# Turning scores and probabilities with VectorE's 32x32 block transposes, in a two-layer attention kernel

**Trace summary.** The page is one execution under the profiler, slowest core; times in us unless marked ns, Lnnn a source line. Parts: engine busy times, 40 slices in busy tenths (PEclk is TensorE's granted clock), DMA queues, the critical chain, the costliest instruction groups (busy, mean ns, idle before and its releaser), DMA issues.

```text
span 1280.0 us, 17536 instructions
## 1 busy us (share of the span) xinstructions
PE 1180.1 (92%) x6248; PEld 944.5 (74%) x6248; DVE 747.5 (58%) x1822; ACT 428.9 (34%) x758; POOL 405.3 (32%) x255
## 2 busy tenths in 40 slices
PE   6999999999999999999999999999999999995404
PEld 5788888888888888787778888888888888875101
DVE  6433333333333333576876666666666666687998
ACT  5633333333333332423232213232323221247204
POOL 4622222222213030432372525252525253410002
PEclk9999999999999999999999999999999999998757
DMA  9120202020202020100220202020101100000001
GB/s 287 35 83 1 82 0 82 0 82 0 82 0 75 7 74 1 47 21 1 82 74 9 74 9 74 8 74 8 63 19 33 49 4 31 2 1 1 0 0 66
DMA packets 45236, 52.56 MB, mean 41 GB/s; under 512 B 7568, under 2 KB 24592, under 8 KB 45200
## 3 DMA queue, kind: packets, MB, share of 16 engines
q1 hardware_dynamic: 44240, 51.02, 12.2%
q0 software_dynamic: 384, 1.05, 0.5%
q10 hardware_dynamic: 576, 0.02, 0.0%
HBM read 49.99 MB, written 2.10 MB: 41 GB/s over the span
## 4 chain that ended last, share of the span: by engine, by line
PE 83%; DVE 12%; ACT 2%; issue 1%; DMA 1%; SPq 0%; DVEq 0%; POOL 0%; ACTq 0%
PE ring L388 23%; PE ring L390 22%; PE ring L389 22%; PE scores L474 4%; PE ring L569 4%; DVE rot L1473 2%; DVE rot L1469 2%; PE scores L484 2%; PE scores L498 2%; DVE rot L1471 2%; PE ring L506 1%; DMA wq_raw<-in_wq 1%; PE scores L407 1%; DVE z_lo L1179 1%; DVE ring L1514 0%
## 5 line engine op out<-in xcount | busy, mean ns | idle before, releaser
L388 PE MATMUL ring<-z_hi,wq_hi 128*128 128x512 f32 x512 | 202.5, 396 | 2.5 <-DVE z_lo L1179 2.5
L388 PE MATMUL ring<-wo_hi,o_hi 128*128 128x512 f32 x512 | 203.4, 397 | 0.1
L390 PE MATMUL ring<-wo_hi,o_lo 128*128 128x512 f32 x512 | 199.8, 390 | 0.0
L390 PE MATMUL ring<-z_hi,wq_lo 128*128 128x512 f32 x512 | 199.6, 390 | 0.0
L389 PE MATMUL ring<-z_lo,wq_hi 128*128 128x512 f32 x512 | 199.5, 390 | 0.0
L389 PE MATMUL ring<-wo_lo,o_hi 128*128 128x512 f32 x512 | 199.5, 390 | 0.0
L1200 DVE TENSOR_TENSOR x<-ring,x 128x512 f32<-128x512 f32 x128 | 88.3, 690 | 186.9 <-PE ring L390 186.8
L1056 POOL TENSOR_TENSOR probs<-probs,row_inv_sb 128x512 f32<-128x512 f32 x64 | 65.5, 1044 | 326.9 <-DVE row_inv_sb L1230 326.9
L852 ACT ACTIVATE o_hi<-ring 128x512 fp32r<-128x512 f32 x128 | 68.0, 601 | 250.2 <-PE ring L569 250.2
L1247 DVE TENSOR_TENSOR probs_t_lo<-scores,probs_t_hi 128x512 fp32r<-128x512 f32 x64 | 41.2, 687 | 166.8 <-ACT probs_t_hi L826 166.4
L388 PEld LDWEIGHTS ring<-z_hi,wq_hi 128*128 128x128 f32 x512 | 96.2, 188 | 21.9 <-DVE z_lo L1179 2.7
(11 more groups left out here) (260 smaller groups left out, 2120.8 us busy)
## 6 DMA issues: line engine op xcount, KB each, us to landing
wq_raw<-in_wq SPq DMA_DIRECT2D x16, 1024.0 KB, 7.1
wo_raw<-in_wo SPq DMA_DIRECT2D x16, 1024.0 KB, 5.4
wk_raw<-in_wkv SPq DMA_DIRECT2D x8, 256.0 KB, 6.4
wv_raw<-in_wkv SPq DMA_DIRECT2D x8, 256.0 KB, 2.7
wk_raw<-in_wk SPq DMA_DIRECT2D x8, 256.0 KB, 7.3
wv_raw<-in_wv SPq DMA_DIRECT2D x8, 256.0 KB, 2.8
out_x<-x SPq DMA_DIRECT2D x8, 256.0 KB, 2.2
rot<-in_ctx_t SPq DMA_DIRECT2D x4, 256.0 KB, 5.9
```

The source lines that it names most:

```text
L388: pe.matmul(dst, hi_a[c], hi_b[c], start=(c == 0), stop=False)
L390: last = pe.matmul(dst, lo_a[c], hi_b[c], start=False, stop=stop and c == n - 1)
```

**Starting point.**

| | before |
|---|---|
| time, median of 3 | 1283.73 us (1283.58 to 1283.99) |
| profiled execution: own time / span | 1281.85 / 1280.0 us |
| busy TensorE / its weight loads | 1180.1 us (92%) / 944.5 us (74%) |
| busy VectorE | 747.5 us (58%) |
| busy ScalarE / GpSimd | 428.9 us (34%) / 405.3 us (32%) |
| granted TensorE clock, mean | 0.969 of full |
| chain that ended last, share by engine | PE 83%, DVE 12%, ACT 2% |
| DMA | 52.56 MB, mean 41 GB/s |

**Computes.**

```python
q = q * cos + _rotate_half(q) * sin
k = k * cos + _rotate_half(k) * sin
...
scores = jnp.einsum('bhqd,bhkd->bhqk', q, k) / jnp.sqrt(jnp.float32(D))
scores = jnp.where(mask == 0, jnp.float32(-1000000000.0), scores)
attn = jax.nn.softmax(scores, axis=-1)
x = jnp.einsum('bhqk,bhkd->bhqd', attn, v)
x = x.transpose(0, 2, 1, 3).reshape(nb, q_len, H * D)
return x @ Wo
```

**Patch.** Scores are made in four column groups (32 keys each, one sequence to each group), and lie as 32 keys x (key half, head, query). VectorE transposes them in 32x32 blocks from PSUM to SBUF; the softmax then runs over the key halves and the 32 keys of a block, all on SBUF. After the normalisation VectorE transposes the probabilities in blocks from SBUF to PSUM, from where their hi and lo parts are taken. The products with the values run in four row groups of 32 keys, two key halves being summed in PSUM. ScalarE's two copies of the scores and all 16 transposes on TensorE in a step are gone. The order of VectorE's work in a step, some waits of TensorE and the loading of the mask follow the new layout.

```diff
@@ TensorE: scores
-                    for d in range(2):
-                        for b in (2 * d, 2 * d + 1):
-                            for odd in range(2):
-                                seq = 2 * b + odd
-                                mm = pe.matmul(scores[S * odd:S * odd + S, d, (b % 2) * GH * S:(b % 2 + 1) * GH * S],
-                                               k[:, seq * S:seq * S + S], q_by_seq[:, seq].rearrange("p h s -> p (h s)"),
-                                               start=True, stop=True)
-                        mm.then_inc(a["scores_t_ready"], 1)
-                def turn_scores():
-                    pe.wait_ge(a["scores_t_out"], s * 2 + 2)
-                    for hp in range(2):
-                        for b in range(PAIRS):
-                            mm = pe.transpose(scores[:, hp, tok(b)], scores_t[:, b, hp * P:(hp + 1) * P], ident[:])
+                    for f in range(2):
+                        for kh in range(2):
+                            for i in range(QUADS):
+                                seq = QUADS * f + i
+                                at = seq * S + kh * BLK
+                                mm = pe.matmul(scores[quad(i), f, kh * GH * S:(kh + 1) * GH * S], k[:, at:at + BLK],
+                                               q_by_seq[:, seq].rearrange("p h s -> p (h s)"), start=True, stop=True)
                         mm.then_inc(a["scores_ready"], 1)
...
-                def turn_probs():
-                    for hp in range(2):
-                        pe.wait_ge(a["probs_ready"], s * 2 + hp + 1)
-                        for b in range(PAIRS):
-                            mm = pe.transpose(scores[:, hp, tok(b)],
-                                              probs[:, hp, 2 * b:2 * b + 2, :].rearrange("p b k -> p (b k)"), ident[:])
-                        mm.then_inc(a["pt_ready"], 1)
...
@@ TensorE: probabilities x values
-                for d in range(2):
-                    if d and not first:
-                        pe.wait_ge(a["o_added"], s * 4 - 4 + 2)
-                    for b in (2 * d, 2 * d + 1):
...
-                            for odd in range(2):
-                                rows = slice(S * odd, S * odd + S)
-                                mm = pe.matmul(bank(h, 11 + 2 * d + odd)[:, cols], v[rows, b, :], probs_t[rows, b, :],
-                                               start=start, stop=stop)
-                                if stop and b % 2:
+                for f in range(2):
+                    pe.wait_ge(a["pt_split"], s * 2 + f + 1)
+                    for v, probs_t, start, stop in ((v_hi, probs_t_hi, True, False), (v_hi, probs_t_lo, False, False),
+                                                    (v_lo, probs_t_hi, False, True)):
+                        for kh in range(2):
+                            for i in range(QUADS):
+                                mm = pe.matmul(bank(h, 11 + i)[:, f * GH * S:(f + 1) * GH * S], v[quad(i), kh, f, :],
+                                               probs_t[quad(i), f, kh, :], start=start and kh == 0, stop=stop and kh == 1)
+                                if f and stop and kh:
                                     mm.then_inc(a["pv_ready"], 1)
...
@@ ScalarE
-                for d in range(2):
-                    act.wait_ge(a["scores_t_ready"], s * 2 + d + 1)
-                    act.activation(scores_t[:, 2 * d:2 * d + 2, :].rearrange("p b n -> p (b n)"), scores[:, d, :], ACT.Copy)\
-                        .then_inc(a["scores_t_out"], 1)
...
@@ VectorE, step
+                for f in range(2):
+                    dve.wait_ge(a["scores_ready"], s * 2 + f + 1)
+                    dve.transpose(probs[:, f], scores[:, f, :]).then_inc(a["scores_turned"], 1)
...
+                def turn_probs():
+                    for f in range(2):
+                        dve.wait_ge(a["probs_ready"], s * 2 + f + 1)
+                        dve.transpose(scores[:, f, :], probs[:, f]).then_inc(a["pt_ready"], 1)
...
                 if first:
                     values_low()
+                turn_some((0, 1))
...
+                turn_probs()
+                turn_some((2,))
...
+                probs_t_low()
+                turn_some((3, 4))
                 if not first:
                     values_low()
```

More of the change, by code:

```diff
@@ L33 @@
 PAIRS = HB // 2
+QUADS, BLK = 4, 32
+ROWS = GH * S // BLK
 EXPERTS, RANK = 8, 16
@@ L205, in half, with qk_order @@
             return slice(h * HALF, (h + 1) * HALF)
+        def qk_order(first, layer):
+            if not first:
+                return tuple(range(GH + 1))
+            return (GH,) + tuple(range(GH)) if layer else tuple(range(GH))
         def qk_done(a):
             return a["qk_out"] if layer_of(a) else a["qk_read"]
-        probs_flat = probs[:].rearrange("p a b k -> p (a b k)")
+        probs_flat = probs[:].rearrange("p a n -> p (a n)")
         bias_rows = (bo_row[:], probs_flat[:, 0:D])
         gate_wide_sb = probs_flat[:, D:].rearrange("p (t n) -> p t n", n=P)
-        scores_t = probs_flat.rearrange("p (b n) -> p b n", b=PAIRS)
         q_by_seq = q[:].rearrange("p a n -> p (a n)").rearrange("p (b h s) -> p b h s", b=HB, h=GH)
@@ L221, in by_seq, with quad, by_row, row_view @@
             return ap.rearrange("p (b s) -> p b s", s=S)
[L223 to L233, removed]
+        def quad(i):
+            return slice(i * BLK, (i + 1) * BLK)
+        def by_row(ap):
+            return ap.rearrange("p (a n r) -> p a n r", a=2, r=BLK)
+        def row_view(ap):
+            return ap.rearrange("p (a n r) -> p n a r", a=2, r=BLK)
+        def over_keys(rows):
+            return rows.unsqueeze(1).unsqueeze(3).broadcast_to([P, 2, ROWS, BLK])
+        def in_tokens(ap):
+            return ap.rearrange("p (b a r) -> p b a r", a=2, r=BLK)
+        def in_quads(ap):
+            return ap.rearrange("p (a b r) -> p b a r", a=2, r=BLK)
+        def o_view(o, i):
+            return o[:].rearrange("p h (f i q) -> p i f h q", f=2, i=QUADS)[:, i]
+        def pv_bank(s, i):
+            return bank(s, 11 + i).rearrange("p (f h q) -> p f h q", f=2, h=GH)
         table_rows = rot[:].rearrange("p a n -> p (a n)").rearrange("p (t n) -> p t n", n=2 * P)
@@ L335, in _ @@
             sp.dma_start(bias_rows[0], bo0.partition_broadcast(P)).then_inc(row_in, 16)
-            for i in range(2):
-                sp.dma_start(probs[S * i:S * i + S].bitcast(I32).rearrange("p a b k -> p (a b) k"),
-                             mask.rearrange("b q k -> q b k")).then_inc(mask_in, 16)
+            for i in range(QUADS):
+                for a in range(2):
+                    sp.dma_start(probs[quad(i), 0, :].bitcast(I32).rearrange("p (f a k) -> p a f k", f=B // QUADS, a=2)[:, a],
+                                 mask.rearrange("(f i) (a c) k -> i a c f k", i=QUADS, c=BLK)[i, a]).then_inc(mask_in, 16)
             load_wo(0, 0)
@@ L408, in norm_turn, with project_qk @@
                     last.then_inc(zt_ready, 1)
-            def project_qk(a, h, dst_of, new_set=None, previous=None, prologue=False, keys=True, before_last=None):
+            def project_qk(a, h, dst_of, new_set=None, previous=None, prologue=False, products=range(GH + 1), before_last=None):
                 if new_set is not None and not prologue:
@@ L414, in project_qk @@
                     pe.wait_ge(wq_lo_done, new_set + 1)
-                for i in range(GH):
+                for i in products:
+                    if i == GH:
+                        if before_last is not None:
+                            before_last()
+                        if new_set is not None:
+                            pe.wait_ge(wk_hi_done, new_set + 1)
+                            pe.wait_ge(wk_lo_done, new_set + 1)
+                        if previous is not None:
+                            pe.wait_ge(a["o_split"], previous + GH)
+                        split_product(dst_of(1 + GH), chunks(wk_hi), chunks(wk_lo),
+                                      chunks(ctx_hi, half(h)), chunks(ctx_lo, half(h))).then_inc(a["qk_ready"], 1)
+                        continue
                     if prologue and layer_of(a):
@@ L492, in step @@
                     pe.wait_ge(wv_lo_done, n + 1)
[L493 to L500 removed]
                 def turn_values():
                     pe.wait_ge(a["vt_out"], s + 1)
[L505 removed]
+                    for b in range(HT):
                         mm = pe.transpose(bank(h, 6)[:, tok(b)], v_t[:, tok(b)], ident[:])
@@ L535, in step @@
                     project_qk(a, 1 - h, lambda j: bank(h, j), new_set=(n + 1 if h else None),
[L536 to L539, removed]
+                               previous=(None if first else s * 4 - 4), products=qk_order(first, layer_of(a)))
                 if not first:
@@ L547, in step @@
                         pe.wait_ge(wo_lo_done, n_wo + 1)
-                    pe.wait_ge(a["qk_read"], s * 5 + 5 + GH)
```

(197 more changed lines are left out.)

63 lines of the change are left out of this document (20 added, 43 removed).

**Effect.** Run time went down by 4.2%.

| | before | after |
|---|---|---|
| time, median | 1283.86 us | 1230.45 us (1228.4 to 1231.14) |
| ratio | 1 | 0.958, 95% interval 0.9565 to 0.9598 |
| profiled execution: own time / span | 1281.85 / 1280.0 us | 1230.79 / 1229.0 us |
| busy TensorE / VectorE | 1180.1 / 747.5 us | 1124.8 / 855.4 us |
| busy ScalarE / GpSimd | 428.9 / 405.3 us | 396.6 / 405.7 us |

What follows compares the result with a forecast made beforehand. TensorE was taken to bound the attention steps: 1283.7 us, less 50.6 for the removed transposes, plus 5 for stretched rounds, gives 1238 us, range 1224 to 1270 (faster 0.88, same 0.04, slower 0.08).

Steps and rivals of the forecast that it cites:

- TensorE bounds the attention steps, so what leaves its queue leaves the time: Middle of layer 1: TensorE busy 420.00 of 420.00 us, VectorE 286.89, so removed queue time is saved unless new waits arise.
- Two blocks of transposes at 0.79 us in each of 32 steps, 50.6 us: Attention steps: removing two blocks of eight TensorE transposes, taken as alike at 0.79 us each, saves 50.6 us.
- Twice as many matmuls in four groups take no more rounds; 5 us allowed for stretch: Scores and value products: rounds stay at 8 and 12 if four groups overlap; 0.15 us a step allowed, 5 us total.
- If the groups did not overlap, 138 us more and a slower kernel: Value products at 0.12 us each: 5.8 instead of 1.4 us a step, about 1371 us; slower kernel given 0.08.
- half-way case: Value products alone: rounds of four take twice as long as pairs, costing 46 us and ending near 1279 us.
- VectorE takes four passes, 2.8 us a step, up to 81% of a step, with several microseconds of slack: VectorE per step: four added passes at about 0.69 us; layer 1 load from 68% to some 81%, several microseconds of slack.
- No new wait: Attention steps: softmax starts about 3 us earlier, results due only after the output projection, so TensorE gets no new wait.

**Why the prediction was right, and which term was mis-sized.**

The main cause of the outcome: the kernel is 53.4 us faster because the 16 transposes of a step no longer hold TensorE's queue, which sets the pace of both attention layers. With 16 transposes put back into the changed kernel as dead work, and everything else of it kept, it took 1284.8 us, the old kernel's time of 1283.2 to within 0.2%; with 12 of the 16 left out of the old kernel, and nothing else of the change made, it took 1243.9 us, 39.3 us less. The forecast was 1238 us in a range of 1224 to 1270; measured were 1230.45 us.

- *TensorE bounds the attention steps, so what leaves its queue leaves the time.* Right. It was busy for 420.00 of 420.00 us in the middle of layer 1 before, and is for 360.00 of 360.00 us after.
- *Two blocks of transposes at 0.79 us in each of 32 steps, 50.6 us.* The mechanism was right, the size too small. An inner step went from 33.23 to 31.45 us: 1.78 us, not 1.58. The 0.79 us were read from the start of the first block to the start of the next product, and the second block was taken to be alike. It is not: it holds the queue for 0.87 us, from 833.03 to 833.90. And behind the first block the next product's successor also came late: the products there start at 819.31, 819.63 and 819.86 us, 0.32 us once, where 0.23 is the pace, so that this block cost about 0.88 us. Sixteen transposes put back into the changed kernel confirm it: 1.75 us, 0.109 us each. At 1.78 us a step the term is 57 us.
- *Twice as many matmuls in four groups take no more rounds; 5 us allowed for stretch.* The mechanism was right, the allowance was not needed: the value products take 1.63 us from their start to the scores, before 1.62, and a round of four comes every 0.12 us as a round of two did. This is the other half of why 1238 was too high. The Trainium skill's page TensorE: Matmul & The Clock Gate, section "Part 3: Packing small matmuls — row/col tiling", gives 3.07 times for four row groups with 512 columns; here, with 256 columns, the rounds of four kept the pace of the rounds of two. No run here times one row group by itself, so the 3.07 is not tested.
- *If the groups did not overlap, 138 us more and a slower kernel.* The danger was real, its price too high. With the same products ordered group after group, the kernel took 1280.5 us: 50 us of the gain gone. The 48 products then took 3.33 us a step, not the 5.8 forecast, because each group began with the third of the six products of the group before, 0.35 us behind it, so that two groups ran together. That is the prediction's half-way case, rounds of twice the time for the values alone, priced at 1279 us.
- *VectorE takes four passes, 2.8 us a step, up to 81% of a step, with several microseconds of slack.* Right: the passes take 2.6 us, VectorE is busy for 82% of an inner stretch of layer 1, and finishes what the value products need 4.7 us ahead of them. Its subtractions of the row maximum also grew, by 34 us over the kernel, which the prediction did not have; the slack took that too. With each block transpose done twice the inner step stayed at 31.45 us. The Trainium skill's page VectorE: DVE Perf Modes, section "The three transpose paths", says that VectorE turns blocks of 32x32 each by itself and no 128x128 as a whole; the change lays the scores out so that such blocks are enough, and two passes over 128x512 take 1.30 us here.
- *No new wait.* Right for the inner steps, missed at the ends of the layers. In the changed kernel TensorE waits 4.3 us for a query of the second step of layer 1 and 2 x 2.0 us for the split results of the last step of each layer, because the four banks of value products now finish together. The old kernel waited elsewhere, among others 2.7 us for the rotary turn in the first step of layer 1. The three steps around the joint of the two layers gained 0.7 us where 5.3 were due; this loss, less 1.0 us that the stretch behind the last scores gained beyond its due, is about the difference between 57 us and the measured 53.4. How much each wait contributes was not tried by itself. The two profiles lie only 51.0 us apart, since the profiled execution of the old kernel came to its first scores 2.8 us earlier than the kernel after, at a granted clock of 1.00 instead of 0.95; with 12 transposes left out the old kernel was as late as the new one, so this is not shown to belong to the change.

So the sum of 1283.7 - 50.6 + 5 missed by 7.5 us: about 6 us too little for the transposes and 5 too much for the rounds, of which about 4 were lost again around the joint of the layers, where it expected no new wait.

**What to carry to other kernels.**

On a saturated engine, price a block of work by the period of the loop, or by all that starts late behind it, and each block by its own rows: one block's start to the next start, taken for both blocks, missed 0.2 us a step here, about a tenth of the gain. Work may cost more elsewhere than it saves (107.9 us of VectorE for 55.3 us of TensorE) and still pay, if the other engine's results are due microseconds later; look at the time between its last result and its use, not at its busy share. The doubled products in small row groups were free here with neighbours in the queue in different groups, and cost 50 us with one group after the other, so put the row group in the innermost loop.

**What the runs showed of the hardware that was not expected.**

VectorE's subtraction of the row maximum had its input in PSUM before and has both inputs in SBUF now. When GpSimd splits weights in SBUF at the same time, the new one waits. VectorE's and GpSimd's timeline of the kernel after, first a step of layer 0 without a GpSimd pass at that time, then the step after it, in which GpSimd splits weights:

```profile
159.04 1.28 DVE L1213 TENSOR_TENSOR probs<-probs,row_max_sb 128x512 f32<-128x512 f32 x2
...
188.80 4.61 POOL L1005 TENSOR_TENSOR wo_lo<-wo_raw,wo_hi 128x2048 fp32r<-128x2048 f32 x1 [7.03 <-ACT wo_hi L751]
189.30 1.28 DVE L1210 TENSOR_REDUCE row_max_sb<-probs 128x8 f32<-128x512 f32 x2
190.50 4.07 DVE L1213 TENSOR_TENSOR probs<-probs,row_max_sb 128x512 f32<-128x512 f32 x2
```

The pair takes 4.07 us instead of 1.28: its first pass takes 3.47 us instead of 0.68 and ends 0.56 us after GpSimd's pass, which ends at 193.41. The row maximum, one input from SBUF, is not slowed in the same pass. In the old kernel the pair of subtractions at 197.95 us took 1.28 us, its first pass wholly beside a GpSimd pass from 194.18 to 198.79 us. This agrees with the Trainium skill's page GPSIMD Engine Reference, section "1. Specifications", which says that GpSimd shares its SBUF interfaces with VectorE and that VectorE's instructions with two SBUF inputs contend for them. Over the kernel the 64 subtractions went from 40.9 to 74.8 us, 34 of the 107.9 us that VectorE is busy longer (the block transposes take 86.2). In the inner steps it stays hidden in VectorE's slack: they all last 31.45 us.

When TensorE had stood for 4.3 us in layer 1, the scores behind it ran at the lower level of the clock. Windows and timeline of the kernel after:

```profile
621.50:625.20 3.70, 3.69 (x33) 1.50 (x33) 1.84 (x3) 0.00 (x0) 3.70 (x1) 0.50 0.00 0
```

```profile
621.51 3.64 PE L498 MATMUL scores<-q,k 128*32 128x256 f32 x32 [4.28 <-POOL q L1029]
```

The granted clock is 0.50, that is 1.2 of 2.4 GHz, and the scores take 3.64 us instead of 1.93. The six products behind them take 2.56 us (625.09 to 627.65) instead of 1.51 in the inner step above (783.39 to 784.90). So this wait costs about 7 us and not 4.3. The old kernel had the same behind its wait of 2.7 us for the rotary turn, where the clock was 0.50 too.
